# Row moments of four blocks worked up together in the first pass and in SAGE3 of a graph network kernel

## The diff under test

- `bn_stats` leaves the count, mean and M2 (the sum of squared deviations) of two halves of 64 features. `bn_aggr` (four per block) is gone. For four blocks at once, 16 numbers per partition, VectorE makes the difference and the sum of the half means, `32 * dif * dif`, and adds the two M2: five instructions. ScalarE takes the root once per four blocks, with 1/128 as its scale; reciprocal, scale (SAGE3 only) and shift are also one instruction per four blocks.
- The rows to be normalised lie in eight buffers `row_bufs` (the four `res_rows`, and four pieces of `keys`, a table that is used before the passes) instead of four, in both passes. In NORM they were the four `x_rows`.
- The stage lists of NORM and SAGE3 are re-laid. The pass over blocks is `for_ring` everywhere (eight blocks per turn of the loop, the rest peeled), `for_blocks` (four per turn) is gone. A step of `for_ring` passes on one more value, `u`, the turn of the ring. Stages of the four other layers are as before.

```diff
+        row_bufs = [t[:, :] for t in res_rows] + [keys[:, n * BLOCK:(n + 1) * BLOCK] for n in range(UN)]
 @block.sync, NORM
-                    sp.wait_ge(s["out_ready"], before("out_ready", NORM, t, k))
-                    load_x(x_rows[k], b, last, s["x_loaded"][k])
+                    wait_row_free(NORM, t, k, b)
+                    if isinstance(b, int) and b == UN:
+                        sp.wait_ge(s_placed, 1)
+                    load_x(row_bufs[r], b, is_last(b), s_row_in[r])
-                for_blocks(sp, [(3, load), (0, store)], NORM)
+                for_ring(sp, [(8, load), (0, store)])
 @block.sync, SAGE3
+            def keep_rows(ph, t, k, r, b):
+                sp.wait_ge(s["res_added"], done("res_added", ph, t, k))
+                sp.dma_start(rows(residual, b), row_bufs[r]).then_inc(s_row_kept[r], 16)
-                    stages = [(13, load), (3, other), (0, store)]
+                    stages = [(18, load), (4, keep), (8, other), (0, store)]
 @block.scalar
-            def deviation(ph, t, k):
-                act.wait_ge(s["stats"], done("stats", ph, t, k))
-                act.wait_ge(s["rstd"], before("rstd", ph, t, k))
-                act.activation(std[k][:, :], mv[k][:, :, 1], ACT.Sqrt, bias=eps[:, 0:1]).then_inc(s["std"], 1)
+            def deviation(ph, t, r):
+                if r % UN == UN - 1:
+                    q = r // UN
+                    act.wait_ge(s_var, group_done(ph, t))
+                    act.activation(std[q][:, :], var[q][:, :], ACT.Sqrt, bias=eps[:, 0:1], scale=1.0 / D).then_inc(s_std, 1)
...
-                for_blocks(act, [(0, n_finish), (1, n_deviation)], NORM)
+                for_ring(act, [(0, n_finish), (4, n_deviation)])
...
-                    stages = [(10, rows_out_t), (11, stage_idx), (3, l_prod_out), (1, l_deviation), (0, l_finish)]
+                    stages = [(15, rows_out_t), (16, stage_idx), (7, l_prod_out), (0, l_finish), (4, l_deviation)]
 @block.vector
-            def aggregate(ph, t, k):
-                dve.wait_ge(s_moments, nth([NORM, SAGE3], ph, t, k))
-                passed(dve, "dve")
-                for i in range(RPP):
-                    last_op = dve.bn_aggr(mv[k][:, i, :], bn6[k][:, i, :])
-                last_op.then_inc(s["stats"], 1)
+            def halves(q):
+
+                return [bn6[q][:, :, n] for n in (1, 4, 2, 5)]
+
+            def differ(ph, t, r):
+                if r % UN == UN - 1:
+                    q = r // UN
+                    mean_a, mean_b, _, _ = halves(q)
+                    dve.wait_ge(s_moments, nth([NORM, SAGE3], ph, t, UN - 1))
+                    dve.tensor_tensor(dif[q][:, :], mean_a, mean_b, ALU.subtract).then_inc(s_dif, 1)
+                    dve.tensor_tensor(tot[q][:, :], mean_a, mean_b, ALU.add).then_inc(s_dif, 1)
+
+            def square(ph, t, r):
+                if r % UN == UN - 1:
+                    q = r // UN
+                    dve.wait_ge(s_dif, group_done(ph, t) * 2)
+                    dve.scalar_tensor_tensor(var[q][:, :], dif[q][:, :], D / 4.0, dif[q][:, :], ALU.mult, ALU.mult).then_inc(s_square, 1)
+
+            def add_square(ph, t, r, n):
+                if r % UN == UN - 1:
+                    q = r // UN
+                    ready, done_now = ((s_square, s_part_var), (s_part_var, s_var))[n]
+                    dve.wait_ge(ready, group_done(ph, t))
+                    dve.tensor_tensor(var[q][:, :], var[q][:, :], halves(q)[2 + n], ALU.add).then_inc(done_now, 1)
...
-                    stages = [(0, n_invert), (1, n_statistics), (0, n_shift), (1, count_tile(0)), (1, n_aggregate),
-                              (1, count_tile(1)), (0, add_degrees)]
+                    stages = [(0, n_invert), (1, n_differ), (2, n_statistics), (0, n_shift), (1, n_square), (1, count_tile(0)), (1, n_add(0)),
+                              (0, add_degrees), (1, n_add(1)), (1, count_tile(1))]
...
-                    stages = [(0, l_aggregate), (6, load_starts), (5, fold_margin), (2, l_combine), (0, l_invert), (1, l_residual),
-                              (0, l_scale), (0, l_shift), (6, add_first), (8, onehots), (6, add_second), (1, l_statistics)]
+                    stages = [(0, l_invert), (1, l_differ), (7, load_starts), (6, fold_margin), (3, l_combine), (0, l_scale), (1, l_square),
+                              (2, l_residual), (0, l_shift), (1, l_add(0)), (7, add_first), (1, l_add(1)), (9, onehots), (7, add_second),
+                              (2, l_statistics)]
 @block.tensor
-                    stages = [(10, turn_rows), (6, sum_slots), (3, dense)]
+                    stages = [(11, turn_rows), (7, sum_slots), (4, dense)]
```

More of the change, by code:

```diff
@@ L89 @@
 STAGES = {
-    "x_loaded": (16, range(7)),
+    "x_loaded": (16, LAYERS),
     "turned": (1, LAYERS),
@@ L103 @@
     "res_added": (1, [SAGE3]),
-    "stats": (1, [NORM, SAGE3]),
-    "std": (1, [NORM, SAGE3]),
-    "rstd": (1, [NORM, SAGE3]),
     "out_ready": (1, range(7)),
     "stored": (16, range(7)),
-    "res_loaded": (16, [SAGE3, GCN3]),
-    "res_stored": (16, [SAGE3]),
+    "res_loaded": (16, [GCN3]),
     "agg_loaded": (16, LAYERS),
@@ L135, in nth, with lap_done, group_done @@
     return turn * UN + (k + 1 + BLOCKS * phases.index(phase))
+def lap_done(phase, lap, r):
+    return (lap + (1 if phase == NORM else 1 + len(range(r, BLOCKS, RING)))) * 16
+def group_done(phase, turn):
+    return turn + (1 + TURNS * [NORM, SAGE3].index(phase))
 def shifted(t, k, b, d):
@@ L223, in build, with pair_of @@
         idx_four = [sb(f"idx_four{k}", [P, UN * PAIR], I32) for k in range(RING // UN)]
[L224 to L228, removed]
+        def pair_of(name, shape):
+            return [sb(f"{name}{q}", shape) for q in range(RING // UN)]
+        bn6 = pair_of("bn6", [P, UN * RPP, 6])
+        dif, tot, var, std, scale, shift = [pair_of(n, [P, UN * RPP]) for n in ("dif", "tot", "var", "std", "scale", "shift")]
         s = {name: sem(name) if unit == 1 else [sem(f"{name}{k}") for k in range(UN)] for name, (unit, _) in STAGES.items()}
@@ L245, in build @@
         s_idx, s_root, s_root_t, s_root_parts, s_roots, s_cut = sem("s_idx"), sem("s_root"), sem("s_root_t"), sem("s_root_parts"), sem("s_roots"), sem("s_cut")
+        s_row_in, s_row_kept = [[sem(f"{n}{r}") for r in range(RING)] for n in ("s_row_in", "s_row_kept")]
         s_moments, s_inverse, s_scaled = sem("s_moments"), sem("s_inverse"), sem("s_scaled")
+        s_dif, s_square, s_part_var, s_var, s_std, s_rstd = [sem(n) for n in ("s_dif", "s_square", "s_part_var", "s_var", "s_std", "s_rstd")]
         s_dve, s_passed = sem("s_dve"), {e: sem(f"s_passed_{e}") for e in ("sp", "pool", "dve")}
@@ L318, in build @@
         block = ctx.enter_context(nc.Block())
[L321 to L343, removed]
         def for_ring(eng, stages):
@@ L353, in step @@
                     if 0 <= n + a < BLOCKS:
-                        stage((n + a) // UN, (n + a) % UN, (n + a) % RING, n + a)
+                        stage((n + a) // UN, (n + a) % UN, (n + a) % RING, n + a, (n + a) // RING)
             for n in range(-most, 0):
@@ L360, in for_ring @@
                     for a, stage in stages:
-                        stage(lap * (RING // UN) + (k + a) // UN, (k + a) % UN, (k + a) % RING, lap * RING + (k + a))
+                        stage(lap * (RING // UN) + (k + a) // UN, (k + a) % UN, (k + a) % RING, lap * RING + (k + a),
+                              lap + (k + a) // RING)
             for n in range(laps * RING, BLOCKS):
@@ L456, in layer_stored, with load_residual @@
                 if ph == GCN3:
-                    for k in range(UN):
-                        sp.wait_ge(s["res_stored"][k], done("res_stored", SAGE3, TURNS - 1, k))
-            def load_residual(ph, t, k, b, last):
+                    for r in range(RING):
+                        sp.wait_ge(s_row_kept[r], 16 * len(range(r, BLOCKS, RING)))
+            def load_residual(ph, t, k, r, b, u):
                 if ph == SAGE3:
[L463 to L467, removed]
+                    wait_row_free(ph, t, k, b)
+                    if not (isinstance(u, int) and u == 0):
+                        passed(sp, "sp")
+                        sp.wait_ge(s_row_kept[r], u * 16)
+                        passed(sp, "sp")
+                    load_x(row_bufs[r], b, is_last(b), s_row_in[r])
                 else:
@@ L470, in load_residual, with store_rows @@
                     sp.dma_start(res_rows[k][:, :], rows(residual, b)).then_inc(s["res_loaded"][k], 16)
[L472 to L475, removed]
+            def keep_rows(ph, t, k, r, b):
+                sp.wait_ge(s["res_added"], done("res_added", ph, t, k))
+                sp.dma_start(rows(residual, b), row_bufs[r]).then_inc(s_row_kept[r], 16)
+            def store_rows(ph, t, k, r, b):
                 sp.wait_ge(s["out_ready"], done("out_ready", ph, t, k))
@@ L548, in load, with other, keep, store @@
```

(120 more changed lines are left out.)

185 lines of the change are left out of this document (82 added, 103 removed).

## What the kernel has to compute

```python
h = relu(layernorm(x))                    # the first pass (NORM); no weight, eps 1e-5
for l in 0, 1, 2:                         # SAGE1, SAGE2, SAGE3
    mean = segment_sum(h[src], dst) / max(deg, 1)
    h = mean @ Wl[l] + bl[l] + h @ Wr[l]
    if l < 2: h = relu(h)
x = x + h                                 # the residual, kept for the end
h = relu(layernorm(x))                    # made in SAGE3's own pass
for l in 0, 1, 2:                         # GCN1, GCN2, GCN3
    h = segment_sum((h @ W[l])[src] * norm_src, dst) * norm_dst + b[l]
    if l < 2: h = relu(h)
out = x + h
```

## The kernel as it stood

| | before |
|---|---|
| median of 3 runs | 4961.53 us |
| the profiled execution | 4953.83 us |
| span of its trace | 4952.0 us |
| VectorE (DVE) busy | 4079.6 us (82%) |
| TensorE (PE) busy | 3962.1 us (80%) |
| ScalarE (ACT) busy | 3436.2 us (69%) |
| first and last `bn_stats` of NORM | 262.8 and 859.7 us |
| first and last `bn_stats` of SAGE3 | 2280.2 and 3273.6 us |

### One profiled run, no edit

How to read it: one execution, slowest core, us unless ns; L and a number is a source line. 1 busy time by engine, 2 the same in 40 slices (tenths; PEclk the granted TensorE clock), 3 DMA queues, 4 the chain that set the end, 5 groups by cost and what they waited for, 6 DMA issues and landing times.

```text
span 4952.0 us, 135483 instructions
## 1 busy us (share of the span) xinstructions
PE 3962.1 (80%) x25907; PEld 3133.5 (63%) x25907; DVE 4079.6 (82%) x12230; ACT 3436.2 (69%) x10097; POOL 2459.7 (50%) x2380
## 2 busy tenths in 40 slices
PE   0045554999997999986888888879998999988888
PEld 0011111899996999984666666657777777766666
DVE  6988888788888888876888888878886778878888
ACT  0056565888886888875777777767776777756666
POOL 2000000666664666643333333447776777767776
PEclk9999999999998999998999999999999999999999
DMA  2045555666664666655777777768887888889998
GB/s 61 0 140 173 171 172 164 185 198 198 198 198 143 199 197 197 199 174 176 229 226 229 229 227 230 232 212 250 251 252 220 247 251 250 247 266 313 313 312 284
DMA packets 594774, 1041.48 MB, mean 210 GB/s; under 512 B 127956, under 2 KB 129684, under 8 KB 594699
## 3 DMA queue, kind: packets, MB, share of 16 engines
q1 hardware_dynamic: 518283, 883.84, 52.6%
q0 software_dynamic: 76416, 156.83, 14.8%
HBM read 628.11 MB, written 412.67 MB: 210 GB/s over the span
## 4 chain that ended last, share of the span: by engine, by line
DVE 28%; issue 23%; PE 21%; ACT 9%; DVEq 7%; DMA 6%; POOL 3%; ACTq 1%; SPq 1%; POOLq 0%
PE bank L1482 8%; DVE ring L1258 6%; DVE bn L1162 6%; ACT result L690 5%; PE bank L1489 4%; POOL slot_rows L622 3%; DVE onehot L1218 3%; DMA slot_rows<-h_a,idx_four 3%; DMA slot_rows<-h_b,idx_four 3%; PE bank L1496 3%; PE bank L1514 2%; DVEq L1232 2%; ACT part L672 2%; DVE part L1140 2%; PE bank L1497 2%
## 5 line engine op out<-in xcount | busy, mean ns | idle before, releaser
L622 POOL DMA_INDIRECT slot_rows<-h_a,idx_four x1176 | 1204.0, 1024 | 1835.6 <-issue 1264.2
L622 POOL DMA_INDIRECT slot_rows<-h_b,idx_four x1176 | 1230.7, 1047 | 609.6 <-issue 529.5
L1258 DVE TENSOR_TENSOR ring<-ring,bank 128x368 f32 x2352 | 1250.0, 531 | 120.8 <-PE bank L1498 43.5
L1218 DVE TENSOR_SCALAR onehot<-cst,slot_place 128x368 fp32r<-128x368 f32 x2352 | 904.1, 426 | 0.2
L672 ACT ACTIVATE part<-bank,inv_deg 128x128 f32<-128x128 f32 x2352 | 671.3, 368 | 167.4 <-PE bank L1489 163.5
L1514 PE MATMUL bank<-cst,x_rows 128*128 128x128 f32 x4704 | 719.4, 277 | 83.6 <-DMA x_rows<-h_a 47.8
L1496 PE MATMUL bank<-onehot,slot_hi 128*128 128x368 f32 x1960 | 759.3, 387 | 26.2 <-issue 7.2
L732 ACT COPY ring<-bank 128x512 f32<-128x512 f32 x1176 | 711.2, 605 | 21.8 <-PE bank L1514 21.8
L1482 PE MATMUL bank<-w_g,ring 128*128 128x128 f32 x4704 | 683.5, 288 | 0.0
L1482 PEld LDWEIGHTS bank<-w_l,ring 128*128 128x128 f32 x4704 | 614.5, 194 | 105.5 <-issue 65.8
L1482 PE MATMUL bank<-w_l,ring 128*128 128x128 f32 x4704 | 636.8, 279 | 33.1 <-DVE ring L1270 23.5
(11 more groups left out here) (168 smaller groups left out, 4920.0 us busy)
## 6 DMA issues: line engine op xcount, KB each, us to landing
h_a<-result SPq DMA_DIRECT2D x588, 256.0 KB
x_rows<-h_a SPq DMA_DIRECT2D x588, 256.0 KB
h_b<-result SPq DMA_DIRECT2D x588, 256.0 KB
x_rows<-h_b SPq DMA_DIRECT2D x588, 256.0 KB
residual<-res_rows SPq DMA_DIRECT2D x196, 256.0 KB, 3.8
res_rows<-residual SPq DMA_DIRECT2D x196, 256.0 KB
x_rows<-x SPq DMA_DIRECT2D x195, 256.0 KB
res_rows<-x SPq DMA_DIRECT2D x195, 256.0 KB
```

What stands on the lines that cost most here:

```text
L622: pool.indirect_dma_start(slot_rows[k][:, j, :], None, H_IN[ph][:, :], bass.IndirectOffsetOnAxis(ap=idx_four[r // UN][:, k * PAIR + j:k * ...
L1218: last_op = dve.tensor_scalar(onehot[k][:, j, :], place_iota, slot_place[:, bass.ds(b * PAIR + j, 1)], None, ALU.is_equal)
L1258: return dve.tensor_tensor(at, at, slot_banks(ph, k)[j][:, 0:WIN].rearrange("d (i p) -> d i p", i=RPP), ALU.add)
```

## A guess before measuring

The prediction took VectorE's stream to set the pace in SAGE3, and its loop with ScalarE's root to hold NORM. Its sum was 4961 - 122 (NORM) - 84 (SAGE3) + 14 (ends) = 4769 us, given as 4770, range 4700 to 4860.

## Measured

Change in run time: -1.7%.

The changed kernel takes 4879.58 us (median of 4 runs, 4873.11 to 4882.28) against 4961.55 us: the ratio is 0.9833, with a 95% interval of 0.9816 to 0.9851. It is 82 us faster, where 192 us had been forecast. The profiled execution has a span of 4871.3 us, against 4952.0.

What follows compares the result with a forecast made beforehand.

Steps and rivals of the forecast that it cites:

- NORM's gain: NORM: 2.4 us per block expected instead of 3.05, a gain of 0.62 x 196 = 122 us.
- the loop of shift, normalisation, root and reciprocal: NORM: ties VectorE and ScalarE; VectorE idles 0.35 us per block for the root; groups of four blocks remove the wait.
- The small instructions: NORM: seven more VectorE instructions per four blocks, at 0.16 to 0.18 us each, 0.29 us per block.
- the work saved: SAGE3: VectorE loses aggregation, waiting and three small instructions, gains eight per four blocks; net 0.68 us per block.
- discount for TensorE: SAGE3: TensorE's 4.3 us and its exchange with VectorE let only 0.43 us per block through, giving 84 us.
- the way to a slower kernel: SAGE3: normalisation bursts and longer distances make ScalarE delay product evictions, 1 us per block, about 5050 us; chance slower 0.03.
- The ends of the passes: NORM and SAGE3: filling and draining take some three more steps at each end of the two passes, 14 us.
- SAGE3: -84 us forecast: SAGE3: 4.75 us per block expected instead of 5.17, a gain of 84 us.

## Review

### Why the prediction was wrong

**The main cause.** The change gained 82 us instead of 192 because the re-laid stage lists of SAGE3 (NORM's gain came in full) put new waits on the path that VectorE, TensorE and ScalarE share. First, VectorE's read of 16 ring positions from its table, once per eight blocks, went from 1.83 to 4.50 us (median), since it now begins 56 bytes into each 64 of the table instead of 48. Second, ScalarE's copy of the transposed rows was put 8 blocks ahead of the product's eviction instead of 7, so that an eviction can start only after TensorE's next transposition and two copies. With these two undone by a new start of the read and a 14 for the copy's 15, and all else of the change kept, the kernel took 4689.73 us, 190 us less than the changed kernel's 4879.58 and 80 less than forecast. Third, ScalarE takes the root of a group behind a block's four normalisations; with it ahead of them as well the kernel took 4630.1 us.

**NORM: right, in mechanism and size.** The forecast was that the loop of shift, normalisation, root and reciprocal would be cut, that VectorE would then fill its time, and that a block would take 2.4 us instead of 3.05, 122 us in all. A block takes 2.36 us, VectorE is busy for 59.15 of 60 us, and the last store of NORM comes 128.7 us earlier. The forecast's 122 us are 0.62 x 196; its own 3.05 to 2.4 would be 0.65 a block, 127 us. The small instructions had been put at 0.16 to 0.18 us on 16 numbers and took 0.16 to 0.19, the reciprocal 0.25. With VectorE full, the doubled buffers and the 225 GB/s (before 171) can have held little up.

**SAGE3, the work saved: right.** VectorE was to lose 0.54 us of busy work and 0.14 of waiting per block. Its busy time from 2400 to 3000 us fell from 523.4 / 116 = 4.51 us per block to 433.6 / 111 = 3.91, 0.60 us.

**SAGE3, the step that failed.** The prediction took VectorE's saved time through to the block's period, with a discount for TensorE, and gave the new stage lists only a cost at the two ends of a pass. It assumed that every wait outside the moments stays as it was. In fact VectorE's idle time grew from 0.66 to 1.50 us per block (600 - 523.4 over 116, 600 - 433.6 over 111), 0.84 us against the 0.60 saved, and the period went from 5.17 to 5.41 us. The diff had all three on the page: the `7` of `load_starts`, the pair 15 and 7 against 10 and 3, and `l_finish` ahead of `l_deviation`. The prediction named the second as the way to a slower kernel ("ScalarE holds up the product evictions"), but as an effect of bursts and longer distances, and gave a slower kernel 3%. What cost was one engine's distance of 8 beside another's of 7: in the kernel before, with nothing but ScalarE's copy put from 7 to 8 ahead of the eviction, the time rose by 26 us. The read of the table was in nobody's sum: it is a register instruction, and the profile counts none of them as busy, so that its wait stands as "issue" before the next instruction.

**SAGE3, the discount for TensorE: not needed.** The forecast let 0.43 of VectorE's 0.68 us per block through, for TensorE's sake. With the read and the copy put right SAGE3 took 851.5 us from first to last residual store, 146 less than before the change, 0.75 us per block. So this term was too small by itself; without the two waits the forecast of 4770 would have missed on the other side, by 80 us.

**How the parts add.** A turn of SAGE3's loop is eight blocks: 41.4 us before, 43.1 after the change. With the read alone moved to a better place the kernel took 4818.24 us, with the copy alone put back 4816.86, with both 4689.73. 61 and 63 us alone, 190 together, and with either alone the turn stopped at 41.0 us. That the removal of one wait exposes the other is the plain reading, but it is argued: once the copy was put back, moving the read gave 127 us (4816.86 to 4689.73), while the read itself became shorter by 6.02 - 1.92 us, 94 us in 23 turns.

The changed kernel and the two with one wait left also had a granted TensorE clock of 0.92 to 0.95 from 2400 to 2900 us, the one with neither 1.00. (The kernel before has 0.97, and with the copy's distance of 8 it has 0.98, so this wait does not always bring the clock down.) The clock has two levels, 1.2 and 2.4 GHz, and at this place it fell after TensorE had stood still: in the changed kernel TensorE waits 1.98 us for VectorE's addition until 2716.84 us, the granted clock is 1.00 up to 2718 us and 0.50 from 2719 to 2721, and the eight matmuls of a product from 2718.97 on take 1.92 us instead of the 1.05 of the three blocks before. TensorE's timeline in the changed kernel:

```profile
2712.26 1.05 PE L1537 MATMUL bank<-w_l,ring 128*128 128x128 f32 x8
...
2716.84 0.89 PE L1553 MATMUL bank<-onehot,slot_rows 128*128 128x368 f32 x2 [1.98 <-DVE ring L1293]
...
2718.97 1.92 PE L1537 MATMUL bank<-w_l,ring 128*128 128x128 f32 x8
```

The Trainium skill, page "TensorE: Matmul & The Clock Gate", section "HAM oscillation — how this bites in real kernels", tells of a kernel in which a wait in each round of the loop brings the clock down each time, so that every round starts slow. Here the trace agrees in part: the clock fell after this wait, but between 2400 and 3000 us TensorE waited 151 times for VectorE's addition and the granted clock was still 0.95. As an estimate from the rows, 0.92 (the read alone put right) means 16% of a turn of 41.0 us at the lower level, 6.6 us, in which a TensorE that is busy throughout loses 3.3 us of work; the turn with both edits is 5.6 us shorter. So up to 3.3 of the 5.6 can be the clock. No run separates them.

**The ends of the passes: not contradicted.** 14 us were put down for longer filling and draining of the two passes. From SAGE3's last residual store to the end of the kernel it is 10 us more, with the three passes after it in that figure; NORM's own part is inside its 128.7 and was not measured apart.

**The range.** 4700 to 4860 us did not hold 4879.58. The term that was mis-sized is SAGE3: -84 us forecast, +37 measured.

### What to carry to other kernels

When a change re-lays a software pipeline, write down for each pair of engines that hand over to each other how many blocks apart the two stages are, before and after. A distance that grew by one on one engine alone can be a wait in every block (here 26 to 129 us in all), and an instruction that moved behind a longer one in the same engine's order a wait in every group (here 60 us). Look at register reads on the queue, too: they are not in the busy time, they show as "issue" before the next instruction, and here their price depended on which entry of the table they began at.

### What the runs showed of the hardware that was not expected

**A read of a table into registers costs by where it begins.** Bytes are counted from the start of the table; shortest duration seen in each place:

| begins at | bytes | us | where |
|---|---|---|---|
| multiple of 16 | 16 | 0.34 | first blocks of SAGE1, before |
| 8 past a multiple of 16 | 16 | 0.96 | first blocks of SAGE3, after |
| 0 of 64 | 64 | 1.10 | SAGE3, read moved to block 8n + 8 |
| 32 of 64 | 64 | 1.10 | SAGE1, before |
| 48 of 64 | 64 | 1.11 | SAGE3, before |
| 56 of 64 | 64 | 3.87 | SAGE3, kernel before with the read at 8n + 7 |

0.96 / 4 and 3.87 / 16 are both 0.24 us per entry of 4 bytes. On a multiple of 16 bytes the step from 16 to 64 bytes costs (1.10 - 0.34) / 3 = 0.25 us per further 16 bytes. So one price of about 0.25 us fits all rows, paid per 16 bytes from such a place and per entry from a place 8 bytes past one; that each is then one fetch is a guess from this, and other places were not tried. On top comes something that varies with what else runs: the same read at byte 56 took 3.88 us (median) in the kernel before with its read put there, 4.50 in the changed one and 6.02 in that with the copy put back. In the kernel with only the read moved, the five reads of 1.10 us between 2400 and 2900 us are those beneath which ScalarE stood still, while TensorE and the DMA were at work; those of 2.2 to 2.4 us had 0.7 to 0.9 us of ScalarE's work beneath them. It is not ScalarE alone, as the reads of 3.88 us had 3.6 us of it, with TensorE and GpSimd idle. What it is stays open. The Trainium skill, page "DMA: Bandwidth & Descriptors", section "Latency and other measured facts", gives about 600 ns as the floor of a `tensor_load`. The trace has 0.34 us for 16 bytes, so here the floor is lower.

**A backward branch can cost 5 us.** In the kernel before with all VectorE stages one block further ahead, VectorE's queue stood 5.0 us (median of the turns in SAGE3) between the branch and the first instruction of the body; in the seven other kernels it is 0.27 us. The kernel before has the same 303 recorded instructions per turn. The cause stays open.

**The clock in NORM.** The granted clock fell from 1.00 to 0.52 over most of NORM (360 to 700 us) when TensorE became busier (219.55 of 340 us instead of 171.37). So here it fell while TensorE did more, not less. The counting matmuls took the same time (507 ns instead of 511), and VectorE, which set the pace, was busy for 335.7 of the 340 us, so no cost of it shows.
